# Graph layer on one core: VectorE's work in another order, edge features split a tick earlier, and twenty instead of ten tiles of gathered rows

## The chip, the cores and the metric

The kernel runs on one NeuronCore of a Trainium2 chip. The metric is the device time of one execution in microseconds. TensorE (PE in the profile, its weight loads PEld), VectorE (DVE), ScalarE (ACT), GpSimd (POOL) and SyncE (SP) each work through a queue of their own, and wait on semaphores for each other. All instructions and their order are written out by hand; no scheduler moves them.

## The reference

Two message passing layers over 2500 nodes and 80,000 edges, sorted by destination, with 256 features a node. Layer 0 sums, per destination, a matrix chosen by the edge's type times the source's row, and normalises. Layer 1, where the change lies, is cut here to what is computed:

```python
ei   = concatenate([x[src], edge_attr], -1)          # 256 + 64 features for each of 80000 edges
core = maximum(ei @ W1 + b1, 0.0) @ W2 + b2
gate = sigmoid(ei @ Wg + bg)
agg  = segment_sum(gate * core, dst)                 # 2500 nodes
out  = layernorm(agg + x) * gamma + beta
x    = layernorm(x + out)                            # all in float32
```

## The kernel before

Edges are handled in tiles of 128, five tiles (`GROUP`) to a group, 125 groups. Layer 0 takes the first 840 us or so and is not touched. At its end ScalarE has written a table to HBM: for each node, its row times the upper part of `W1` and of `Wg`, with the biases, 512 values. Layer 1 then needs, for an edge, the table's row of its source plus the product of its 64 edge features.

Layer 1 goes by *ticks*. One tick starts a *chunk* of two tiles (`WIDE`), 313 chunks in all. Ten ticks (`PER`) make a *quad* (four groups, twenty tiles); in the code `k` is the tick in its quad (0 to 9), `i` the quad, and `chunk_at(k, i, lag)` is the chunk that was started `lag` ticks ago. A helper `ticks` unrolls ten ticks at a time and loops over quads. The stages of chunk u are:

- GpSimd gathers the two tiles of table rows into the ring `rows` (L417), one indirect DMA a tile. The ring has ten tiles before, so the gather of a chunk waits for `msg` of the chunk five before it, which last reads those slots (L415). The node indices come through `src_slot`, two slots, loaded by SyncE (L368).
- SyncE loads 640 edges' features into `edge_f` (L363), twice, into partitions 0 to 63 and 64 to 127. ScalarE copies them to `edge_r`, rounded to TensorE's fast float32 format (`split_hi`, L530), and VectorE writes the rounding error into the lower half (`split_lo`, L1107, two instructions a group). Both buffers have two slots (`q`, the group's parity).
- TensorE, in tick u: transposes the gathered rows of chunk u into PSUM (`turn_rows`, L820); multiplies the edge features of chunk u+1 (`edge_products`, L803 to L809), after it has waited for that group's `edge_split`, and for `h_lo` and the gates of chunk u-1, whose banks it overwrites; and makes the second product of chunk u-1 (`second_product`, L834 to L836), after its `h_lo` and after ScalarE has put `b2` into the bank (L597). Once in a quad, in tick 1, it sums twenty tiles of messages by destination (`sums`, L775, 40 short matmuls).
- ScalarE, in tick u: relu of the transposed chunk, rounded, `h_hi` (L583); sigmoid of the gates (L592); `b2` into the bank of chunk u (L597); in four ticks of ten a `split_hi`.
- VectorE, in tick u before: `msg` of chunk u-2 (gate times core, L1182); the gates' pre-activation of chunk u (L1196, called *gates add* below); the rounding error `h_lo` of chunk u (L1199); in four ticks `split_lo`, in four a one-hot matrix of destinations (L955), and once a quad four additions of the turned sums to `sumT1` (L1172), whose offsets are read into registers by `bases_of` (L1146).

From quad 12 on (`BEAT0`) a *beat* of one tile of 125 output nodes runs beside each quad: `stage_sums`, `turn_sums`, `variance_of_sums`, `deviation` (a Sqrt on ScalarE, L549, for which the function table is loaded and afterwards, for the Sigmoid, loaded again), `scale_and_shift`, `norms`, `residual`, `variance_of_residual`. `beat_at(k, beat, when)` puts each in one tick: `when` counts ticks from the beat's start, so 11 is tick 1 of the next quad. The functions end in a drain after the last chunk, where the last node tile is done with nothing beside it.

Every engine meets its part of a tick in the order of the code, so an instruction that waits holds all behind it on its engine.

Of the kernel before, what the change touches and what calls it, by code (L numbers as in the profile page):

```python
# [12 lines left out]
P = 128  # L13
GROUP = 5
# [12 lines left out]
def build(nc, x, xT, src, dst, etype, edge_T, basis, comp, loop_w, bias0,  # L27
# [24 lines left out]
    with ctx:  # L52
# [89 lines left out]
        rows = sb("rows", [P, 2 * GROUP, 2 * D])  # L142
# [29 lines left out]
        src1_in = [sem(f"src1_in{q}") for q in range(2)]  # L172
        edge_in = [sem(f"edge_in{q}") for q in range(2)]
        edge_hi, edge_split = sem("edge_hi"), sem("edge_split")
        row_in = [sem(f"row_in{q}") for q in range(2 * GROUP)]
# [135 lines left out]
        def row_slots(u, ten):  # L311

            at = ten * WIDE % (2 * GROUP)
            return at, slice(at, at + width_of(u))
# [4 lines left out]
        def row_count(ten, it):  # L319

            return 16 * (2 * it + ten // GROUP + 1)
# [21 lines left out]
        def _(sp):  # L343
# [30 lines left out]
            for q in range(2):  # L374
                load_edges(q, q, 0)
            sp.wait_ge(xb_out, 16 * NT)
            with sp.Fori(1, NT + 1) as i:
                for q in range(2):
                    load_edges(q, 2 * i + q, i)
                load_nodes(i - 1)  # L380
            with sp.Fori(NT + 1, PAIRS) as i:
                for q in range(2):
                    load_edges(q, 2 * i + q, i)
            load_edges(0, G - 1, PAIRS)
# [4 lines left out]
        def _(pool):  # L389
# [19 lines left out]
            def gather_rows(q, g, i):  # L409
                pool.wait_ge(src1_in[q], 16 * (i + 1))  # L410
                settle(pool)
                for j in range(GROUP):
                    ten = q * GROUP + j
                    if ten % WIDE == 0 and not (static(g) and g < 2):
                        pool.wait_ge(msg_ready, GROUP * i + ten // WIDE - (GROUP - 1))  # L415
                        settle(pool)
                    pool.indirect_dma_start(  # L417
                        out=rows[:, ten, :], out_offset=None, in_=h_table,
                        in_offset=bass.IndirectOffsetOnAxis(ap=src_slot[:, q, j:j + 1], axis=0)
                    ).then_inc(row_in[ten], 16)  # L420

            rounds(pool, 2, gather_rows)

        @block.scalar
        def _(act):
# [142 lines left out]
            def layer1(windows):  # L569
# [7 lines left out]
                def tick(k, i, beat):  # L577
# [21 lines left out]
                    at = group_at(k, i, -3, 0)  # L599
# [42 lines left out]
        def _(pe):  # L642
# [124 lines left out]
            def layer1(windows):  # L767
# [21 lines left out]
                def edge_products(k, i, lag):  # L789
# [8 lines left out]
                    at, _ = row_slots(u, ten)  # L798
# [41 lines left out]
                def tick(k, i, beat):  # L840
# [47 lines left out]
        def _(dve):  # L888
# [242 lines left out]
            def residual(beat):  # L1131

                dve.wait_ge(z_normed, beat + 1)
                dve.tensor_tensor(f_z[0:T, :], f_z[0:T, :], gamma_bc[0:T, :], ALU.mult).then_inc(gammas_in, 1)
                dve.wait_ge(gammas_in, beat + 1)
# [17 lines left out]
            def layer1(windows):  # L1153
                split_lo(0, 0, 0)
                split_lo(0, 0, 1)
                dve.wait_ge(sum1_begun, NT)
# [18 lines left out]
                def tick(k, i, beat):  # L1175
                    if at := chunk_at(k, i, 2):
                        u, ten, it = at
# [6 lines left out]
                    if windows == 1 and (at := quad_at(k, i, 5)):  # L1184
                        bases[:] = bases_of(*at)
                    added = [(at[0], four, bases[four]) for lag in (6, 5)
                             if windows == 1 and (at := quad_at(k, i, lag))
                             for four in range(2 * (lag - 5), min(at[1], 2 * (lag - 4)))]
                    if at := chunk_at(k, i, 0):
# [6 lines left out]
                        dve.tensor_tensor(gates, by_edge(2, u, ten), gates, ALU.add).then_inc(pre_ready, 1)  # L1196
                        dve.wait_ge(hi_ready, u + 1)
# [44 lines left out]
                def whole(beat):  # L1242
                    variance_of_sums(beat)
                    scale_and_shift(beat)
                    residual(beat)
# [3 lines left out]
                if windows == 1:  # L1249
                    whole(NT - 1)  # L1250
# [47 lines left out]
```

## Time and profile before

| | us |
|---|---|
| runs, median (lowest to highest of 3) | 1914.11 (1913.61 to 1914.72) |
| the profiled execution's own time | 1911.64 |
| its span in the trace | 1909.7 |
| TensorE busy (matmuls) | 1561.4, 82% |
| TensorE weight loads | 1420.1, 74% |
| VectorE busy | 1148.7, 60% |
| ScalarE busy | 760.0, 40% |
| GpSimd busy | 1213.3, 64% |

The shares are over two layers with different limits, so they are not to be read as one. The page's forty slices show the border at slice 18: up to there TensorE is busy six or seven tenths of the time, and GpSimd, which issues the gathers, seven; behind it TensorE stands at nine tenths and ten, VectorE at seven and ScalarE at six. A matmul's busy time is its length in the pipeline, so a busy TensorE is not at its peak; only the places where the trace says that it was idle, and for whom, are time that it certainly lost. The distances between the same instruction in successive ticks or quads give the pace.

### The profile page before, as it was taken

How to read it: one execution, taken by the hardware profiler on the slowest of the kernel's cores; microseconds unless marked ns; L12 is line 12 of the kernel's file. 1: busy time of each engine (PE TensorE's matmuls, PEld its weight loads, DVE VectorE, ACT ScalarE, POOL GpSimd, SP SyncE). 2: the span in 40 equal slices, each digit the busy share in tenths (PEclk: the TensorE clock that was granted, in tenths of full speed). 3: DMA queues.
4: the chain of work that ended last, by engine and by line, in shares of the span. 5: the costliest groups of instructions: out<-in, count | busy, mean ns of one | idle time of the engine just before them, and what ended most of it. 6: DMA issues, size and time to landing. Idle time of an engine off the chain costs nothing.

```text
span 1909.7 us, 38332 instructions
## 1 busy us (share of the span) xinstructions
PE 1561.4 (82%) x12004; PEld 1420.1 (74%) x12004; DVE 1148.7 (60%) x2503; ACT 760.0 (40%) x1307; POOL 1213.3 (64%) x1257
## 2 busy tenths in 40 slices
PE   4667677768567766769999999999999998999996
PEld 3656666656566665659898989988888888888886
DVE  5444344444434434437777777777777777777776
ACT  3000000000000000026565656666677667676675
POOL 7777777777777777726565655655555555555552
PEclk9788788798888788879999999999999999999998
DMA  5344344344344434447777777767677676776763
GB/s 161 105 117 116 111 118 120 110 116 119 106 118 119 114 111 117 123 117 216 210 216 208 215 213 205 214 195 198 185 200 198 188 197 189 197 201 190 198 192 94
DMA packets 155531, 307.35 MB, mean 161 GB/s; under 512 B 66257, under 2 KB 76702, under 8 KB 155458
## 3 DMA queue, kind: packets, MB, share of 16 engines
q0 software_dynamic: 80000, 245.84, 44.9%
q1 hardware_dynamic: 59032, 44.85, 9.8%
q10 hardware_dynamic: 16426, 15.82, 2.8%
q8 instruction: 30, 0.49, 0.1%
q14 instruction: 43, 0.35, 0.1%
HBM read 296.15 MB, written 10.24 MB: 160 GB/s over the span
## 4 chain that ended last, share of the span: by engine, by line
POOL 32%; issue 22%; PE 21%; DVE 14%; DMA 5%; ACT 3%; DVEq 2%; POOLq 0%; ACTq 0%; SPq 0%
POOL x_rows L402 31%; DVE edge_r L1107 4%; PE bank L775 4%; DMA rows<-node_table,src_slot 4%; DVE rows L1196 3%; PE bank L803 3%; DVE h_lo L1199 3%; PE bank L836 3%; PE bank L834 3%; PE bank L835 3%; PE bank L820 2%; POOL rows L417 2%; DVEq L1146 1%; PE bank L809 1%; PE bank L808 1%
## 5 line engine op out<-in xcount | busy, mean ns | idle before, releaser
L417 POOL DMA_INDIRECT rows<-node_table,src_slot x625 | 594.7, 952 | 474.2 <-DVE msg L1182 256.7
L402 POOL DMA_INDIRECT x_rows<-in_x,src_slot x625 | 615.7, 985 | 193.9 <-issue 189.5
L704 PE MATMUL bank<-whot,x_rows 128*128 128x128 f32 x2500 | 411.7, 337 | 246.4 <-DMA x_rows<-in_x,src_slot 231.8
L704 PEld LDWEIGHTS bank<-whot,x_rows 128*128 128x128 f32 x2500 | 389.5, 247 | 286.7 <-issue 175.2
L834 PE MATMUL bank<-w_hi,h_hi 128*128 128x256 f32 x1250 | 348.1, 279 | 1.0 <-ACT bank L597 1.0
L836 PE MATMUL bank<-w_hi,h_lo 128*128 128x256 f32 x1250 | 348.2, 279 | 0.0
L835 PE MATMUL bank<-w_lo,h_hi 128*128 128x256 f32 x1250 | 347.8, 278 | 0.0
L1182 DVE TENSOR_TENSOR msg<-rows,bank 128x512 f32<-128x512 f32 x313 | 214.3, 685 | 160.0 <-PE bank L775 100.4
L592 ACT ACTIVATE rows<-rows 128x512 f32<-128x512 f32 x313 | 197.7, 631 | 173.8 <-DVE rows L1196 171.0
L997 DVE TENSOR_TENSOR sumT<-sumT,bank 128x256 f32 x125 | 52.8, 422 | 347.2 <-PE bank L704 332.9
L583 ACT ACTIVATE h_hi<-bank 128x512 fp32r<-128x512 f32 x313 | 185.8, 593 | 182.7 <-PE bank L820 180.6
L1196 DVE TENSOR_TENSOR rows<-bank,rows 128x512 f32<-128x512 f32 x313 | 213.8, 683 | 41.6 <-issue 18.4
L803 PE MATMUL bank<-edge_r,we_hi 128*128 128x256 f32 x626 | 189.1, 324 | 60.5 <-DVE edge_r L1107 50.0
L834 PEld LDWEIGHTS bank<-w_hi,h_hi 128*128 128x128 f32 x1250 | 235.4, 188 | 1.4 <-issue 1.4
L1199 DVE SCALAR_TENSOR_TENSOR h_lo<-bank,h_hi 128x512 fp32r<-128x512 f32 x313 | 213.1, 681 | 37.5 <-ACT h_hi L583 37.2
L836 PEld LDWEIGHTS bank<-w_hi,h_lo 128*128 128x128 f32 x1250 | 235.6, 189 | 0.0
L835 PEld LDWEIGHTS bank<-w_lo,h_hi 128*128 128x128 f32 x1250 | 235.4, 188 | 0.0
L820 PE MATMUL bank<-ident,rows 128*128 128x128 f32 x1250 | 194.1, 275 | 13.7 <-DMA rows<-node_table,src_slot 13.6
L597 ACT ACTIVATE bank<-b_bc 128x512 f32<-128x512 f32 x313 | 182.6, 583 | 0.0
L803 PEld LDWEIGHTS bank<-edge_r,we_hi 128*128 128x128 f32 x626 | 118.7, 190 | 80.0 <-issue 54.0
L820 PEld LDWEIGHTS bank<-ident,rows 128*128 128x128 f32 x1250 | 142.0, 140 | 31.8 <-DMA rows<-node_table,src_slot 18.8
L803 PE MATMUL bank<-edge_r,we_lo 128*128 128x256 f32 x626 | 161.7, 281 | 0.0
(99 smaller groups left out, 1920.3 us busy)
## 6 DMA issues: line engine op xcount, KB each, us to landing
edge_f<-in_edge_T SPq DMA_DIRECT2D x250, 160.0 KB
x_rows<-in_x,src_slot POOLq DMA_INDIRECT x625, 2.8
rows<-node_table,src_slot POOLq DMA_INDIRECT x625, 5.4
node_table<-table_s ACTq DMA_DIRECT2D x20, 250.0 KB
src_slot<-in_src SPq DMA_DIRECT2D x250, 2.5 KB, 1.8
xT_s<-in_xT ACTq DMA_DIRECT2D x20, 125.0 KB
x_beta_rows<-xb_s ACTq DMA_DIRECT2D x20, 125.0 KB
f_xb<-x_beta_rows SPq DMA_DIRECT2D x20, 125.0 KB
```

Source lines behind the costliest of these rows:

```text
L402: pool.indirect_dma_start(out=x_rows[:, q * GROUP + j, :], out_offset=None, in_=x, in_offset=bass.IndirectOffsetOnAxis(ap=src_slot[:, q, j ...
L417: pool.indirect_dma_start(out=rows[:, ten, :], out_offset=None, in_=h_table, in_offset=bass.IndirectOffsetOnAxis(ap=src_slot[:, q, j:j + 1 ...
L592: act.activation(gates, gates, ACT.Sigmoid).then_inc(gate_ready, 1)
L704: last = pe.matmul(bank[5 + slot][:, c * NB * WIN:(c + 1) * NB * WIN], x_rows[:, q * GROUP + j, c * P:(c + 1) * P], whot[:, slot, j, :, :] ...
L803: pe.matmul(bank[ten % 2][:, c * 2 * P:(c * 2 + width) * P], part[:, c * P:(c + 1) * P], edges, start=(c == 0 and part is we_hi), stop=Fal ...
L820: last = pe.matmul(bank[ten % 2][:, to:to + P], rows[:, at + j, c * P:(c + 1) * P], ident[:, :], is_transpose=True, start=False, stop=(j = ...
L834: pe.matmul(to, hi, w2_hi[:, c, :], start=False, stop=False, skip_group_check=True)
L835: pe.matmul(to, hi, w2_lo[:, c, :], start=False, stop=False, skip_group_check=True)
L836: last = pe.matmul(to, lo, w2_hi[:, c, :], start=False, stop=(c == C - 1), skip_group_check=True)
L1182: dve.tensor_tensor(msg[:, msg_slots(u, ten), :], rows[:, row_slots(u, ten)[1], D:2 * D], by_edge(4, u, ten), ALU.mult).then_inc(msg_ready, 1)
L1196: dve.tensor_tensor(gates, by_edge(2, u, ten), gates, ALU.add).then_inc(pre_ready, 1)
L1199: dve.scalar_tensor_tensor(out=h_lo[:, half, :, 0:wide], in0=pre_turned(u, ten), scalar=0.0, in1=h_hi[:, half, :, 0:wide].bitcast(F32), op ...
```

## The change

There are two parts.

1. **VectorE's order, and the edge features.** In a tick the gates add of chunk u comes ahead of `msg` of chunk u-2. `split_hi` and `split_lo` are each a tick earlier against the chunk that needs them (lag -3 to -4 and -2 to -3). The one-hot matrices come a tick later (2 to 3), the four additions in ticks 6 and 8 in place of 4 and 5. The parts of a beat lie in other ticks: staging at 9 (was 6), turning at 10 (7), variance of the sums at 11 (8), `deviation` at 11 (9), `scale_and_shift` at 13 (10), `norms` at 14 (11), the scaling by gamma at 15 and the addition of the residual at 20 (both 12), its variance at 21 (13). TensorE's turning of sums waits for the variance of the sums of the beat, VectorE's additions for `z_normed`, `norms` for the turned sums. In the drain the last but one node tile's residual and its variance are now done after the loop.
2. **The rings.** `rows` has twenty tiles, one slot for each tile of a quad, and a gather waits for `msg` of the chunk ten before it. `src_slot` and its semaphores use four slots. SyncE's and GpSimd's loops go by four groups.

```diff
-        rows = sb("rows", [P, 2 * GROUP, 2 * D])
+        rows = sb("rows", [P, QUAD * GROUP, 2 * D])
...
-            def load_edges(q, g, i):
+            def load_edges(four, it):
+                g, q = QUAD * it + four, four % 2
                 if not (static(g) and g < 2):
                     sp.wait_ge(edge_split, 2 * (g - 1))
                 for half in range(2):
                     sp.dma_start(edge_f[half * DE:(half + 1) * DE, q, :],
                                  edge_T[:, bass.ds(g * GE, GE)]).then_inc(edge_in[q], 16)
-                if not (static(g) and g < 2):
+                if not (static(it) and it == 0):
                     for j in range(GROUP):
-                        sp.wait_ge(row_in[q * GROUP + j], 16 * i)
-                sp.dma_start(src_slot[:, q, :], src[g, :, :]).then_inc(src1_in[q], 16)
+                        sp.wait_ge(row_in[four * GROUP + j], 16 * it)
+                sp.dma_start(src_slot[:, four, :], src[g, :, :]).then_inc(src1_in[four], 16)
...
-                    ten = q * GROUP + j
-                    if ten % WIDE == 0 and not (static(g) and g < 2):
-                        pool.wait_ge(msg_ready, GROUP * i + ten // WIDE - (GROUP - 1))
+                    at = four * GROUP + j
+                    if at % WIDE == 0 and not (static(it) and it == 0):
+                        pool.wait_ge(msg_ready, PER * it + at // WIDE - (PER - 1))
...
-                    at = group_at(k, i, -3, 0)
+                    at = group_at(k, i, -4, 0)
                     if at and not (static(at[0]) and at[0] < 2):
                         split_hi(at[1], at[2])
...
-                        if (m := beat_at(k, beat, 6)) is not None:
+                        if (m := beat_at(k, beat, 9)) is not None:
                             act.wait_ge(sum1_added, QUAD * i)
                             stage_sums(m)
-                        if (m := beat_at(k, beat, 9)) is not None:
+                        if (m := beat_at(k, beat, PER + 1)) is not None:
                             deviation(m)
-                        if (m := beat_at(k, beat, PER + 1)) is not None:
+                        if (m := beat_at(k, beat, PER + 4)) is not None:
+                            act.wait_ge(sum1_turned, i)
                             norms(m)
...
                     if windows == 1 and (at := quad_at(k, i, 4)):
+                        if (m := beat_at(k, beat, PER + k)) is not None:
+                            if static(i) and i == QUADS and k > 4:
+                                pe.wait_ge(z_normed, m + 1)
+                            else:
+                                pe.wait_ge(fstats_ready[0], m + 1)
                         turn(at[0], at[1] * WIN)
-                    if windows == 1 and (m := beat_at(k, beat, 7)) is not None:
+                    if windows == 1 and (m := beat_at(k, beat, PER)) is not None:
                         turn_sums(m)
...
                         gates = rows[:, slots, D:2 * D]
                         dve.tensor_tensor(gates, by_edge(2, u, ten), gates, ALU.add).then_inc(pre_ready, 1)
+                    if at := chunk_at(k, i, 2):
+                        weigh_messages(*at)
+                    if at := chunk_at(k, i, 0):
+                        u, ten, it = at
                         dve.wait_ge(hi_ready, u + 1)
...
-                    if at := group_at(k, i, -2, 0):
+                    if at := group_at(k, i, -3, 0):
                         split_lo(at[0], at[1] % 2, 0)
                         split_lo(at[0], at[1] % 2, 1)
                     if windows == 1:
-                        if at := group_at(k, i, 2, 0):
+                        if at := group_at(k, i, 3, 0):
                             g, four, it = at
                             spread(four, g, it, None)
-                        for s, four, base in added:
-                            add(s, four, base, QUAD * s + four)
+                        early, late_two = (5, 6) if static(i) and i == QUADS else (7, 9)
+                        if at := quad_at(k, i, early):
+                            bases[:] = bases_of(*at)
+                            if (m := beat_at(k, beat, PER + k)) is not None:
+                                dve.wait_ge(z_normed, m + 1)
+                            for four in range(min(at[1], 2)):
+                                add(at[0], four, bases[four], QUAD * at[0] + four)
+                        if at := quad_at(k, i, late_two):
+                            for four in range(2, at[1]):
+                                add(at[0], four, bases[four], QUAD * at[0] + four)
...
-                        if (m := beat_at(k, beat, 8)) is not None:
+                        if (m := beat_at(k, beat, 2 * PER + 1)) is not None:
+                            variance_of_residual(m)
+                        if (m := beat_at(k, beat, PER + 1)) is not None:
                             variance_of_sums(m)
-                        if (m := beat_at(k, beat, PER)) is not None:
+                        if (m := beat_at(k, beat, PER + 3)) is not None:
                             scale_and_shift(m)
-                        if (m := beat_at(k, beat, PER + 2)) is not None:
-                            residual(m)
-                        if (m := beat_at(k, beat, PER + 3)) is not None:
-                            variance_of_residual(m)
+                        if (m := beat_at(k, beat, PER + 5)) is not None:
+                            scale_by_gamma(m)
+                        if (m := beat_at(k, beat, 2 * PER)) is not None:
+                            add_residual(m)
```

What stands in a row on VectorE in tick 0 of the loop over quads with beats, before. L1182 is `msg`, L1196 the gates add, L1199 `h_lo`, L1107 `split_lo`, L1125 and L1127 `scale_and_shift`; ISA and REGISTER_ALU rows are semaphore and register work.

```order
L1182 TENSOR_TENSOR msg<-rows,bank 128x512
L1193 ISA
L1194 REGISTER_ALU
L1196 TENSOR_TENSOR rows<-bank,rows 128x2x256
L1199 SCALAR_TENSOR_TENSOR h_lo<-bank,h_hi 128x512
L1105 ISA
L1107 TENSOR_TENSOR edge_r<-edge_f,edge_r 64x320 x2
L1124 REGISTER_ALU
L1125 RECIPROCAL f_rstd<-f_std 125x2
L1127 SCALAR_TENSOR_TENSOR f_shift<-f_mv,f_rstd 125x2
```

The same tick 0 after the change, where L1204 is the gates add, L1195 `msg`, L1211 `h_lo`, L965 a one-hot matrix and L1148 the addition of the residual:

```order
L1202 ISA
L1204 TENSOR_TENSOR rows<-bank,rows 128x2x256
L1193 REGISTER_ALU
L1195 TENSOR_TENSOR msg<-rows,bank 128x512
L1211 SCALAR_TENSOR_TENSOR h_lo<-bank,h_hi 128x512
L965 ISA
L965 TENSOR_TENSOR hot<-dst_rel,iota 128x160
L1147 REGISTER_ALU
L1148 ISA
L1148 TENSOR_TENSOR f_z<-f_z,f_xb 125x256
```

The gates add and `msg` have changed places, and the split and the scale have left tick 0.

VectorE in tick 4 of that loop before, from the read of the offsets (TENSOR_LOAD, L1146) to the second of two additions (L1172):

```order
L1146 TENSOR_LOAD base_row
L1146 ISA x8
L1194 REGISTER_ALU
L1196 TENSOR_TENSOR rows<-bank,rows 128x2x256
L1199 SCALAR_TENSOR_TENSOR h_lo<-bank,h_hi 128x512
L955 ISA
L955 TENSOR_TENSOR hot<-dst_rel,iota 128x160
L1172 ISA
L1172 TENSOR_TENSOR sumT<-sumT,bank 128x2x32
L1169 REGISTER_ALU
L1172 ISA
L1172 TENSOR_TENSOR sumT<-sumT,bank 128x2x32
```

And after, in tick 6, with the load at L1158 and the additions at L1186:

```order
L1211 SCALAR_TENSOR_TENSOR h_lo<-bank,h_hi 128x512
L1158 ISA
L1158 TENSOR_LOAD base_row
L1158 ISA x8
L1194 ISA
L1186 TENSOR_TENSOR sumT<-sumT,bank 128x2x32
L1183 REGISTER_ALU
L1186 ISA
L1186 TENSOR_TENSOR sumT<-sumT,bank 128x2x32
```

The load stood between `msg` and the gates add, ahead of `h_lo`; it now stands behind the tick's `h_lo`, two ticks later, in a tick with no split and no one-hot matrix.

ScalarE in tick 9 of that loop before, the last of a turn, with the table load for the Sqrt (L549) near its end; the load for the Sigmoid follows in tick 0 of the next turn:

```order
L583 ACTIVATE h_hi<-bank 128x512
L592 ACTIVATE rows<-rows 128x2x256
L597 ACTIVATE bank<-b_bc 128x512
L530 ACTIVATE edge_r<-edge_f 128x640
L546 REGISTER_ALU
L549 ACT_TABLE_LOAD
L549 ACTIVATE f_std<-f_mv,eps 125x2
```

After, at the end of tick 1 (L534 is the split, L553 the Sqrt) and the start of tick 2 (L587 `h_hi`, L579 the kept sums, L596 the Sigmoid, L601 `b2`):

```order
L534 ACTIVATE edge_r<-edge_f 128x640
L550 REGISTER_ALU
L552 REGISTER_ALU
L553 ACT_TABLE_LOAD
L553 ACTIVATE f_std<-f_mv,eps 125x2
L587 ACTIVATE h_hi<-bank 128x512
L578 REGISTER_ALU
L579 ACTIVATE sum_rows<-bank 128x256
L596 ACT_TABLE_LOAD
L596 ACTIVATE rows<-rows 128x2x256
L601 ACTIVATE bank<-b_bc 128x512
```

The two table loads have moved from ticks 9 and 0 to ticks 1 and 2, the first of them into the tick in which TensorE does the sums.

## Rows read from the trace of the kernel before

**Rows 1.** The busy times of two stretches: PE, PEld, DVE, ACT, POOL, clock, DMA share, GB/s.
```profile
880.00:1170.00 290.00, 279.98 (x2538) 261.82 (x2538) 217.27 (x414) 178.12 (x315) 171.54 (x183) 1.00 0.77 213
1300.00:1800.00 500.00, 456.70 (x4123) 427.07 (x4124) 378.60 (x784) 346.52 (x595) 275.27 (x289) 0.99 0.70 194
```
**Rows 2.** Waits of TensorE, 880 to 1170 us: waiter, releaser, us, times, longest.
```profile
PE bank L820 <- DMA rows<-node_table,src_slot: 5.8, 8, 1.3
PE bank L803 <- DVE edge_r L1107: 4.9, 9, 0.7
```
**Rows 3.** Waits of TensorE, 1300 to 1800 us.
```profile
PE bank L803 <- DVE edge_r L1107: 34.6, 29, 1.8
PE bank L803 <- DVE h_lo L1199: 8.8, 15, 0.6
```
**Rows 4.** Chain that ended last, three of its sums: start, us, what.
```profile
883.27 2.29 PE bank L775 x40
...
1269.99 2.34 PE bank L775 x40
...
1888.25 2.34 PE bank L775 x40
```
**Rows 5.** Timeline of TensorE in one quad: start, us, operation, idle before it.
```profile
1508.75 0.36 PE L803 MATMUL bank<-edge_r,we_hi 128*128 128x256 f32 x1 [1.73 <-DVE edge_r L1107]
...
1526.94 0.36 PE L803 MATMUL bank<-edge_r,we_hi 128*128 128x256 f32 x1 [0.63 <-DVE edge_r L1107]
...
1532.23 0.60 PE L820 MATMUL bank<-ident,rows 128*128 128x128 f32 x4
...
1534.96 0.60 PE L820 MATMUL bank<-ident,rows 128*128 128x128 f32 x4
...
1535.36 0.35 PE L803 MATMUL bank<-edge_r,we_hi 128*128 128x256 f32 x1
...
1536.38 0.28 PE L834 MATMUL bank<-w_hi,h_hi 128*128 128x256 f32 x1
```
**Rows 6.** Timeline of VectorE in the same quad.
```profile
1515.51 0.31 DVE L955 TENSOR_TENSOR hot<-dst_rel,iota 128x160 f32<-128x160 f32 x1
...
1516.66 0.68 DVE L1182 TENSOR_TENSOR msg<-rows,bank 128x512 f32<-128x512 f32 x1
...
1517.86 0.68 DVE L1199 SCALAR_TENSOR_TENSOR h_lo<-bank,h_hi 128x512 fp32r<-128x512 f32 x1
...
1519.49 0.43 DVE L1112 BATCH_NORM_STATS2 f_stats<-f_z 125x6 f32<-125x256 f32 x1
...
1520.17 0.69 DVE L1182 TENSOR_TENSOR msg<-rows,bank 128x512 f32<-128x512 f32 x1
1521.97 0.69 DVE L1196 TENSOR_TENSOR rows<-bank,rows 128x512 f32<-128x512 f32 x1 [1.11 <-issue]
...
1523.41 0.57 DVE L1172 TENSOR_TENSOR sumT<-sumT,bank 128x64 f32 x2
...
1533.50 0.69 DVE L1199 SCALAR_TENSOR_TENSOR h_lo<-bank,h_hi 128x512 fp32r<-128x512 f32 x1
...
1541.07 0.69 DVE L1199 SCALAR_TENSOR_TENSOR h_lo<-bank,h_hi 128x512 fp32r<-128x512 f32 x1 [1.72 <-ACT h_hi L583]
```
**Rows 7.** Timeline of ScalarE in the same quad.
```profile
1538.22 0.72 ACT L530 ACTIVATE edge_r<-edge_f 128x640 fp32r<-128x640 f32 x1
1538.96 1.28 ACT L549 ACT_TABLE_LOAD   x1
...
1541.05 1.28 ACT L592 ACT_TABLE_LOAD   x1
...
1542.88 0.58 ACT L597 ACTIVATE bank<-b_bc 128x512 f32<-128x512 f32 x1
```
**Rows 8.** Timeline of SyncE: a load of edge features.
```profile
1526.90 1.15 SPq L363 DMA_DIRECT2D edge_f<-in_edge_T  x2
```
**Rows 9.** DMA issues of the whole run: median us from issue to landing last.
```profile
rows<-node_table,src_slot POOLq DMA_INDIRECT x625, 5.4
```

More of the change, by code:

```diff
@@ L171, in build @@
         sum1_begun, table_out, xb_ready, xb_out = sem("sum1_begun"), sem("table_out"), sem("xb_ready"), sem("xb_out")
-        src1_in = [sem(f"src1_in{q}") for q in range(2)]
+        src1_in = [sem(f"src1_in{q}") for q in range(QUAD)]
         edge_in = [sem(f"edge_in{q}") for q in range(2)]
         edge_hi, edge_split = sem("edge_hi"), sem("edge_split")
-        row_in = [sem(f"row_in{q}") for q in range(2 * GROUP)]
+        row_in = [sem(f"row_in{q}") for q in range(QUAD * GROUP)]
         z_ready, pre_ready, gate_ready, turned = (
@@ L311, in row_slots, with edge_slots @@
         def row_slots(u, ten):
-            at = ten * WIDE % (2 * GROUP)
-            return at, slice(at, at + width_of(u))
+            return ten * WIDE, slice(ten * WIDE, ten * WIDE + width_of(u))
+        def edge_slots(ten):
+            return ten * WIDE % (2 * GROUP)
         def msg_slots(u, ten):
@@ L319, in row_count @@
         def row_count(ten, it):
-            return 16 * (2 * it + ten // GROUP + 1)
+            return 16 * (it + 1)
         def pre_turned(u, ten):
@@ L372, in load_nodes @@
                              xb_dram[nodes(n), :]).then_inc(xb_in, 16)
-            for q in range(2):
-                load_edges(q, q, 0)
+            for four in range(QUAD):
+                load_edges(four, 0)
             sp.wait_ge(xb_out, 16 * NT)
[L377 to L384, printed above, removed]
+            with sp.Fori(1, NT + 1) as it:
+                for four in range(QUAD):
+                    load_edges(four, it)
+                load_nodes(it - 1)
+            with sp.Fori(NT + 1, QUADS) as it:
+                for four in range(QUAD):
+                    load_edges(four, it)
+            load_edges(0, QUADS)
             sp.wait_ge(out_done, 16 * NT)
@@ L408, in _, with gather_rows @@
             pool.wait_ge(table_out, 16 * NT)
-            def gather_rows(q, g, i):
-                pool.wait_ge(src1_in[q], 16 * (i + 1))
+            def gather_rows(four, g, it):
+                pool.wait_ge(src1_in[four], 16 * (it + 1))
                 settle(pool)
                 for j in range(GROUP):
-                    ten = q * GROUP + j
-                    if ten % WIDE == 0 and not (static(g) and g < 2):
-                        pool.wait_ge(msg_ready, GROUP * i + ten // WIDE - (GROUP - 1))
+                    at = four * GROUP + j
+                    if at % WIDE == 0 and not (static(it) and it == 0):
+                        pool.wait_ge(msg_ready, PER * it + at // WIDE - (PER - 1))
                         settle(pool)
                     pool.indirect_dma_start(
[L418 to L422, printed above, removed]
+                        out=rows[:, at, :], out_offset=None, in_=h_table,
+                        in_offset=bass.IndirectOffsetOnAxis(ap=src_slot[:, four, j:j + 1], axis=0)
+                    ).then_inc(row_in[at], 16)
+            rounds(pool, QUAD, gather_rows)
         @block.scalar
@@ L797, in edge_products @@
                         pe.wait_ge(pre_ready, u - 1)
-                    at, _ = row_slots(u, ten)
+                    at = edge_slots(ten)
                     pair = edge_r[:, :, :].rearrange("p q e -> p (q e)")
@@ L1129, in scale_and_shift, with scale_by_gamma, add_residual @@
                                          op1=ALU.mult).then_inc(fshift_ready, 1)
-            def residual(beat):
+            def scale_by_gamma(beat):
                 dve.wait_ge(z_normed, beat + 1)
                 dve.tensor_tensor(f_z[0:T, :], f_z[0:T, :], gamma_bc[0:T, :], ALU.mult).then_inc(gammas_in, 1)
+            def add_residual(beat):
                 dve.wait_ge(gammas_in, beat + 1)
@@ L1155, in layer1 @@
                 split_lo(0, 0, 1)
+                split_lo(1, 1, 0)
+                split_lo(1, 1, 1)
                 dve.wait_ge(sum1_begun, NT)
@@ L1175, in tick, with weigh_messages @@
                 def tick(k, i, beat):
-                    if at := chunk_at(k, i, 2):
-                        u, ten, it = at
+                    def weigh_messages(u, ten, it):
                         if ten == 0 and not (static(it) and it == 0):
@@ L1183, in tick @@
                                           by_edge(4, u, ten), ALU.mult).then_inc(msg_ready, 1)
[L1184 to L1188, printed above, removed]
                     if at := chunk_at(k, i, 0):
@@ L1244, in whole @@
                     scale_and_shift(beat)
-                    residual(beat)
+                    scale_by_gamma(beat)
+                    add_residual(beat)
                     variance_of_residual(beat)
```

2 lines of the change are left out of this document (added).

## The prediction

> **What bounds the kernel now.** I read the busy times by stretch first, then TensorE's waits in each stretch, then the chain of waits for the pace of quads, and last the timeline of one quad. Layer 0 is not touched, so everything is decided between about 850 us and the end. There TensorE is the bound: [rows 1] give it 279.98 of 290 us in the stretch without beats, and 456.70 of 500 in the one with beats, while VectorE has 217 and 379 and DMA a share of 0.77 and 0.70. The reader is to see in [rows 2, 3] that nearly all of TensorE's idle time has two kinds of releaser: what its edge products need from VectorE (`split_lo`, or `h_lo` of the chunk before), and, without beats only, gathered rows that have not landed. The pace is read from the sums, one set of 40 matmuls a quad, which the chain passes [rows 4]: from 883.27 to 1269.99 there are 12 quads, 32.23 us each; from there to 1888.25 there are 18, 34.35 us each. So a beat costs a quad 2.1 us, though TensorE gets only four small transposes of it. The rest are waits.
>
> **What the waits cost.** Without beats: 5.8 + 4.9 = 10.7 us in 290 [rows 2], 3.7%, or 1.19 us a quad. With beats: 34.6 + 8.8 = 43.4 us in 500 [rows 3], 8.7%, or 2.98 us a quad. Over the lengths of the two stages, 386.7 and 618.3 us [rows 4], that is 14.3 and 53.7 us, 68 us together. This is the most that the removal of waits can bring; TensorE's own work is the same after the change. The floors are 32.23 - 1.19 = 31.04 and 34.35 - 2.98 = 31.37 us a quad, which differ by the beat's own transposes, as they should.
>
> **Part 1, step by step.** How late may VectorE be? In a tick that nothing disturbs TensorE begins its transposes at 1532.23 and its next tick at 1534.96; the edge products that need this tick's `h_lo` begin at 1535.36 [rows 5]. `h_lo` starts at 1533.50 and takes 0.69 [rows 6], so it has 1535.36 - 1534.19 = 1.17 us to spare. A tick is 2.73 us here; with the quad's floor less the 2.3 us of sums it is 2.9 on average.
>
> VectorE's base load in a tick is three instructions 0.60 us apart, 1.80 (`msg` at 1516.66 to `h_lo` at 1517.86 is two of them) [rows 6]. The pair of splits adds 1519.49 - 1517.86 - 0.60 = 1.03. A one-hot matrix with gamma and the residual takes 1516.66 - 1515.51 = 1.15 for all three; a variance 1520.17 - 1519.49 = 0.68; two additions 0.57; the read of offsets 1.11, of which VectorE does nothing [rows 6]. Before, tick 3 has the split and a variance, 3.5 us, tick 4 the offsets, a one-hot matrix and two additions, 3.7 or so, and tick 5 the split and two additions, 3.4: three ticks in a row above 2.9, right after the sums, behind which `msg` had held all of VectorE. That is the 0.63 us at 1526.94 [rows 5] and the `h_lo` waits of 0.6 [rows 3]. After, splits stand alone in ticks 2, 4, 7 and 9: 2.83 each. Ticks 0, 3, 5 and 8 carry less than a split (tick 8, a one-hot matrix and two additions, some 0.8). Tick 1 has two variances, 1.80 + 1.36 = 3.2 us, in a tick that TensorE's sums make 5.1 long. Only tick 6 is over: 1.80 + 1.11 + 0.57 = 3.48, about 0.65 late, under the 1.17 to spare; tick 7 gives nothing back, 8 and 0 do. The whole is about 27.5 us a quad against 31.4. So I cost VectorE's part at nothing, and take all waits on it as gone, with a margin of 1.17 - 0.65 = 0.5 us in tick 7 as the thinnest cover.
>
> The gates add ahead of `msg` lets the sigmoid start while `msg` waits for the sums. It also puts 0.6 us ahead of `msg`, for which ScalarE's `b2` waits, and GpSimd's gathers. `b2` is wanted only a tick later and the gathers have the ring, so nothing is lost there.
>
> The 1.73 us at 1508.75 [rows 5] is another matter: the split came late since `h_lo` before it came late, since `h_hi` stood behind ScalarE's table load [rows 6, 7] (the 1.72 us at 1541.07 is the next quad's). Moving only the split would leave about 0.8 of it. The load for the Sqrt now goes to tick 1: 1.28 us and a Sqrt of two columns, behind a split, in the tick that the sums lengthen by 2.3 [rows 4], so `h_hi` of tick 2 is not held. The load back comes in tick 2, behind `h_hi` and the kept sums. From its start to the end of `b2` it is 1542.88 + 0.58 - 1541.05 = 2.41 us [rows 7]. It starts when `h_hi` is done, at most 1533.50 - 1532.23 = 1.27 us into the tick, as `h_lo` starts then [rows 5, 6], and after a copy of 256 columns, which is under half of the 0.72 us that 640 take [rows 7]: 1.6 + 2.4 = 4.0 us. TensorE's second product wants `b2` 1536.38 - 1534.96 = 1.42 us into the next tick [rows 5], at 2.73 + 1.42 = 4.15. It fits, by 0.15 at least. This is the second thin cover; if it is gone the price is what is missing, once in each quad with beats.
>
> `split_hi` a tick earlier now comes in the same tick as the edge products whose buffer it overwrites. These end 1.42 us into the tick, and ScalarE gets there only after the relu, done at 1.27, and the sigmoid and `b2` behind it: no wait. The new waits of TensorE's turning (on a variance two ticks back) and of VectorE's additions (on `norms` two ticks back) have a tick or more in hand. In the drain the last but one residual and its variance, 1.1 us, move behind the loop, where VectorE waits anyway for the last sums to be staged and turned. Between 0 and 1.1 us; I take 0, as this cover is over 1 us long.
>
> **Part 2.** With twenty tiles a gather may go eight ticks ahead of its use and not three, some 23 us and not 8.5, against a landing of 5.4 [rows 9]. Its index load follows that of the edge features two groups ahead, also about eight ticks. The 5.8 us of row waits go; with beats there are hardly any, so the ring brings 5.8/290 of 387, 7.7 us, and part 1 the other 60. GpSimd is busy 171.54 of 290 [rows 1], so it holds the pace.
>
> **Sum.** 1911.6 of the profiled execution - 68 = 1843.6. The median of the runs lies 2.5 above the profiled time, so 1846 for the median.
>
> **Rivals.**
> *A thin cover is gone* (25%). VectorE in tick 7, or the table load back in tick 2, comes late by as much as a wait of today, 0.6 us [rows 3], once in each of 30 quads: +18, 1864; in the beats alone +11, 1857. For it: margins of 0.15 and 0.5 us are counted from single rows. Against: lateness is given back in the ticks behind.
> *The ring does not help* (5%): rows stay late because DMA is short, not because the gathers start late. DMA's share of 0.77 at a faster pace becomes 0.80 [rows 1]. Then 7.7 us stay, 1854.
> *Slower than before* (5%): the edge features come late. SyncE's load at 1526.90 is used by ScalarE at 1538.22 [rows 7, 8], 11.3 us, with no wait. After the change the way is still four ticks, with the waits gone from them about 10.7. GpSimd's gathers now come in longer runs of up to sixteen tiles ahead, on the same DMA engines. If a load then took over 10.7 + 0.6 of ScalarE's slack, ScalarE would hold `h_hi` and with it TensorE, for the three groups in four whose way doesn't cross the sums, 94 times. At 0.73 us each, a load of 12.0 us, it eats the 68 us; at 13 us the kernel ends at 1846 + 94 x 1.7 = 2006. Against it: the gathers' mean rate is TensorE's pace, so the run ahead builds up once. The Trainium skill, "DMA: Bandwidth & Descriptors", section "Issuing engines are not separate DMA queues", says that the transfers of all engines run on the same 16 DMA engines and interleave. No row here shows how long a load of edge features takes to land; by that rule a deeper ring can lengthen it, which is why this case keeps its 5%.
>
> **Numbers.** The forecast has 63% (its own range 1839 to 1853), the rivals 25, 5 and 5, and 2% is that new waits eat the gain and leave it as it was. A time within 0.2% (4 us, about what runs of this kernel tell apart) of before has these 2% and as much from thin covers that are gone in several ticks at once, 4%; slower has 5%, faster 91%. The range that leaves out two in ten: 1838 to 1866.
>
> **What would show it.** Right: sums 31.0 us apart before 1270 us or so and 31.4 after; no `edge_r` or row releaser among TensorE's waits; ScalarE's table load right behind the sums' start; GpSimd waiting for `msg` with more than six chunks in hand. Wrong: TensorE's second product waiting for ScalarE's `b2` in tick 3; for `h_lo` in tick 8; ScalarE waiting for a DMA ahead of `edge_r`; a quad pace with beats above 32.

## The result, and the profile after

| | before | after |
|---|---|---|
| runs, median (4 each, one chip) | 1913.86 us | 1818.40 us (1816.44 to 1821.94) |
| ratio of after to before | | 0.9504 (95%: 0.9487 to 0.9520) |
| span of the profiled execution | 1909.7 | 1820.0 |
| TensorE busy, all of it | 1561.4 | 1538.6 |
| TensorE weight loads | 1420.1 | 1421.2 |

The kernel is 95 us faster, where 68 were forecast, and 1818 lies outside the range of 1838 to 1866. The busy times of the stretches that [rows 1] show of before are now, with the same columns (engine busy with its number of instructions, clock, DMA share, GB/s):

```profile
880.00:1170.00 290.00, 290.00 (x2715) 277.67 (x2715) 231.91 (x439) 186.70 (x334) 185.39 (x194) 1.00 0.79 224
1300.00:1700.00 400.00, 400.00 (x3724) 383.95 (x3723) 346.07 (x709) 313.78 (x539) 252.18 (x263) 1.00 0.79 223
```

TensorE is busy in all of both. Of its matmuls no wait at all is listed in either stretch; of its weight loads, which are the second column of numbers, one small pause a quad is left, at the sums:

```profile
PEld bank L825 <- issue: 5.4, 13, 0.4
```

The chain of waits passes the sums, start and length, at a pace that hardly moves (the first, the thirteenth and the last of the 31):

```profile
883.90 2.29 PE bank L780 x40
...
1246.95 2.30 PE bank L780 x40
...
1795.88 2.29 PE bank L780 x40
```

So 12 quads take 363.05 us, 30.25 each, and 18 take 548.93, 30.50 each, against 32.23 and 34.35 [rows 4]. The 30 quads give 1004.98 - 911.98 = 93.0 us. The border with layer 0 has moved by 0.6 (883.27 to 883.90), and from the last of these sums to the end it is 24.1 us, not 21.4 [rows 4]: 2.7 us longer. 93.0 - 0.6 - 2.7 = 89.7, the difference of the spans. The runs' medians differ by 5.8 us more, because the profiled execution of before (1911.6) was 2.2 us faster than its median and that of after (1821.9) 3.5 slower; this part is spread between executions and not priced here. The kernels below don't differ in layer 0, yet their first full sums begin between 877.3 and 883.9 us, and the kernel before had medians of 1913.9, 1909.4, 1906.6 and 1909.2 us beside the four sets of runs. Times are therefore compared within a set, and the mechanism is read from the 30 quads in the traces. Of four profiled executions of the changed loop, three took 911.7 to 912.0 us for them and one 909.7.

### The profile page after: what moved, and what is told of

It is laid out like the page before. It is cut to its first block, busy times and chain, and to the rows that moved or that the text cites. A ratio compares the mean times of both kernels' runs of the same rounds, so it can differ in the third digit from the quotient of the medians.

```text
span 1820.0 us, 38028 instructions
## 1 busy us (share of the span) xinstructions
PE 1538.6 (85%) x12004; PEld 1421.2 (78%) x12004; DVE 1153.8 (63%) x2503; ACT 757.0 (42%) x1307; POOL 1221.9 (67%) x1257
## 4 chain that ended last, share of the span: by engine, by line
PE 53%; POOL 33%; issue 12%; DMA 1%; POOLq 0%; DVE 0%; ACT 0%; SPq 0%; DVEq 0%; ACTq 0%
POOL x_rows L406 33%; PE bank L808 8%; PE bank L839 8%; PE bank L841 8%; PE bank L840 8%; PE bank L825 8%; PE bank L780 4%; PE bank L813 4%; PE bank L814 4%; POOL rows L421 1%; PE bank L790 0%; DMA rows<-node_table,src_slot 0%; PE bank L709 0%; DMA node_table<-table_s 0%; PE bank L699 0%
## 5 line engine op out<-in xcount | busy, mean ns | idle before, releaser
L709 PEld LDWEIGHTS bank<-whot,x_rows 128*128 128x128 f32 x2500 | 394.0, 249 | 283.6 <-issue 178.3
L587 ACT ACTIVATE h_hi<-bank 128x512 fp32r<-128x512 f32 x313 | 186.3, 595 | 217.8 <-PE bank L825 217.6
L1195 DVE TENSOR_TENSOR msg<-rows,bank 128x512 f32<-128x512 f32 x313 | 212.3, 678 | 60.1 <-PE bank L780 54.3
L1211 DVE SCALAR_TENSOR_TENSOR h_lo<-bank,h_hi 128x512 fp32r<-128x512 f32 x313 | 214.6, 686 | 40.2 <-ACT h_hi L587 37.9
L1204 DVE TENSOR_TENSOR rows<-bank,rows 128x512 f32<-128x512 f32 x313 | 215.4, 688 | 14.4 <-DMA rows<-node_table,src_slot 8.6
L596 ACT ACTIVATE rows<-rows 128x512 f32<-128x512 f32 x313 | 196.4, 627 | 37.9 <-DVE rows L1204 37.5
L601 ACT ACTIVATE bank<-b_bc 128x512 f32<-128x512 f32 x313 | 186.6, 596 | 0.0
L813 PE MATMUL bank<-we_hi,edge_r 128*128 128x256 f32 x625 | 159.5, 279 | 0.0
L814 PE MATMUL bank<-we_lo,edge_r 128*128 128x256 f32 x625 | 159.1, 278 | 0.0
```

The costliest lines, as they stand in the source:

```text
L709: last = pe.matmul(bank[5 + slot][:, c * NB * WIN:(c + 1) * NB * WIN], x_rows[:, q * GROUP + j, c * P:(c + 1) * P], whot[:, slot, j, :, :] ...
L813: pe.matmul(to, lhs, we_hi[:, D:2 * D], start=True, stop=False)
L814: last = pe.matmul(to, lhs, we_lo[:, D:2 * D], start=False, stop=True)
L1211: dve.scalar_tensor_tensor(out=h_lo[:, half, :, 0:wide], in0=pre_turned(u, ten), scalar=0.0, in1=h_hi[:, half, :, 0:wide].bitcast(F32), op ...
```

## The experiments

Four kernels in one set, beside a kernel before of 1909.39 us.

**The ring alone.** The kernel before with part 2 of the change only, that is with the functions of SyncE and GpSimd and the slots of the changed kernel:

```diff
-        rows = sb("rows", [P, 2 * GROUP, 2 * D])
+        rows = sb("rows", [P, QUAD * GROUP, 2 * D])
...
```

> The kernel before with the twenty tile ring and four index slots alone. What the changed kernel raised: it gained 95 us where TensorE's waits in the trace of before came to 68. Theory H (each pause of TensorE costs about 0.3 us more than the wait that the row shows, since a matmul's modelled length of 0.28 us covers the start of the pause): row waits of 5.8 us, 8 times in 290, scaled to the 387 us without beats are 7.7 us plus 11 x 0.3 = 3.3, so about 1903. Theory P (the prediction's own: a wait costs what its row shows): 1906. Theory C (the ring also changes TensorE's own pace or its clock): clearly below 1895. H and P both expect the waits for edge_r and h_lo unchanged.

Measured: 1901.09 us, ratio 0.9966 (0.9951 to 0.9981), 6.5 us faster than before on that chip. In the 30 quads it is 4.9. The row waits are gone, but the waits for the split that come behind them grew: TensorE waited 8.3 us for it over the first 12 quads, before 6.8. So what H and P both took for granted, that the other waits stay, was wrong. As gains, H expected 11 us, P 8 and C more than 19. The interval reaches from 3.6 to 9.4 us: it holds P's and excludes the other two. This run is therefore no support for H, and the price of a pause has to be settled by the kernels with added lateness below.

**The order alone.** The changed kernel with the ten tile ring, two index slots, and the functions of SyncE and GpSimd of before.

```diff
-        rows = sb("rows", [P, QUAD * GROUP, 2 * D])
+        rows = sb("rows", [P, 2 * GROUP, 2 * D])
...
```

> The changed kernel with the ten tile ring and two index slots of before: part 1 alone. P: the ring is worth the 8 us of row waits seen before, so 1826. H, with a further thought: at TensorE's new pace, and with msg coming 0.6 us later in the tick, gathers have less time in every quad, also in those with beats; at 0.64 + 0.3 us a quad as in the stretch without beats before, 30 quads, 1818 + 28 = 1846, or more. The two differ by 20 us. TensorE's waits should show rows as the only releaser.

Measured: 1862.9 us, ratio 0.9762 (0.9739 to 0.9784): 37 us above P's time and 17 above H's "1846, or more". TensorE's waits in the first 12 quads are of one kind:

```profile
PE bank L825 <- DMA rows<-node_table,src_slot: 16.8, 23, 1.7
```

Without beats this kernel is even slower than before: 12 quads in 389.3 us, against 386.7. So the ring is worth 4.9 us alone and 43.2 on top of the order (955.2 - 912.0 for the 30 quads). GpSimd waited 91.1 us for `msg` here from 880 to 1268 us, against 73.1 before, which fits a `msg` that comes 0.6 us later in the tick and a TensorE that leaves gathers less time; which of the two weighs more was not separated.

**The ring and the earlier splits.**

```diff
-                    at = group_at(k, i, -3, 0)
+                    at = group_at(k, i, -4, 0)
...
-                    if at := group_at(k, i, -2, 0):
+                    if at := group_at(k, i, -3, 0):
```

> The kernel before with the ring and with split_hi and split_lo a tick earlier; order of msg and gates add, one-hot matrices, additions and beats as before. H: all waits without beats go, 12 x 2.0 = 24 us; with beats the wait of 1.73 shrinks to about 0.8 (h_lo behind the table load), 0.63 and its hidden 0.3 go, 0.59 stays: 18 x 1.85 = 33; 1914 - 57 = 1857. P: 14 + 18 x 1.56 = 42, so 1872. In the trace h_lo is the only releaser left, twice a quad.

Measured: 1868.27 us, ratio 0.9780 (0.9757 to 0.9802). The split is no releaser any more, as expected, but two others took its place, in beats:

```profile
PE bank L807 <- DVE h_lo L1205: 20.8, 36, 0.7
PE bank L838 <- ACT bank L601: 10.7, 18, 0.8
```

The second is new: `b2` of a chunk held up once a quad. And without beats a quad takes 31.27 us, not 30.24: `h_lo` waits stay there too. The stage gained 11.5 us, not the 24 expected. The gain of 41 us on that chip is near P's 42 (H had 57), but by luck: P reached it with the waits without beats gone, and they were not.

**And the gates add ahead of `msg`.**

```diff
...
+                        dve.tensor_tensor(gates, by_edge(2, u, ten), gates, ALU.add).then_inc(pre_ready, 1)
                     if at := chunk_at(k, i, 2):
...
```

> The kernel before with the ring, the earlier splits and the gates add ahead of msg; additions, one-hot matrices and beats where they were. Expected by H: VectorE is 0.6 us earlier behind the sums, so the h_lo wait of 0.59 in tick 4 goes too, 0.9 x 18 = 16 less than without, 1841; the wait behind the table load stays once a quad with beats. Rival: the register load of offsets alone makes tick 4 late, the 0.59 stays, 1857, and only moving additions and beats removes it.

Measured: 1857.6 us, ratio 0.9736 (0.9713 to 0.9759). Without beats a quad is at 30.28 us, TensorE without a listed wait, and `b2` is almost gone (0.2 us in all). H expected a gain of 73 us and the rival 57; it is 51.8. With beats two waits a quad stay, as the rival had it:

```profile
PE bank L807 <- DVE h_lo L1207: 29.8, 34, 1.2
```

The 30 quads of these kernels make a staircase: 1005.0 before, 1000.1 with the ring, 968.3 with the earlier splits, 952.9 with the gates add ahead, 912.0 with the additions, one-hot matrices and beats moved. The last step, 41 us, is the largest. It holds the later read of the offsets, the additions, the one-hot matrices and the beats with their table loads together; which of these brings how much was not separated.

**What a wait costs.** Three kernels give VectorE a known lateness, by copies that nothing reads (shown: two copies, tick 8). They form a second set with the kernel on the drain further down, beside a kernel before of 1906.58 us.

```diff
+                    if windows == 1 and k in (8,) and not (static(i) and (i == 0 or i == QUADS)):
+                        for part in range(2):
+                            dve.tensor_copy(spare[:, part, :], we[:, :])
                     if at := group_at(k, i, -3, 0):
                         split_lo(at[0], at[1] % 2, 0)
```

> The changed kernel with two copies of 128x512 on VectorE (about 0.6 us each, to a tile that nothing reads) ahead of the splits of tick 8, in each quad but the first and last: a lateness of known size, to weigh a TensorE wait against what it costs. Both theories: 1.2 us on top of a margin of about 1.2 makes a small wait or none. H: each wait costs 0.3 us more than its row shows; P: what it shows. With one wait of 0.1 to 0.5 us a quad: H 1830, P 1826; with none, 1818.

> As with two copies, but four, 2.4 us in tick 8: the wait is 1.2 us longer than with two, once (or in two parts) a quad, 29 quads. Between the two kernels the time must grow by 29 x 1.2 = 35 us less what VectorE's slack still takes, and the sum of TensorE's waits by as much: a slope of 1 in both theories. H: time added over the changed kernel = sum of the waits shown + 0.3 x their number. P: = sum of the waits shown.

> Four copies in each of ticks 3, 5 and 8: three or more waits a quad. It separates the two terms: by H, the time added less the waits shown is three times that of the kernel with one such tick (about 3 x 29 x 0.3 = 26 us against 9), by P it is nothing in both. A third theory (a constant cost of a quad, not of a wait) expects the same 9 us in both.

Measured: 1824.22, 1848.98 and 1872.07 us. For the 30 quads, from the trace, over the 911.98 us of the changed kernel. *Shown* is the sum of the waits of TensorE's matmuls with their number; *pauses* is how many its weight loads had beyond the one a quad that the changed kernel has too:

| kernel | added us | shown us | pauses | (added - shown) / pauses |
|---|---|---|---|---|
| two copies in tick 8 | 11.2 | 0.9 (5) | 27 | 0.38 |
| four copies in tick 8 | 31.5 | 22.0 (30) | 30 | 0.32 |
| four in ticks 3, 5 and 8 | 55.2 | 32.7 (48) | 74 | 0.30 |
| the kernel before | 93.0 | 64.8 (79) | 97 | 0.29 |
| ring alone | 88.1 | 60.3 (67) | 89 | 0.31 |
| order alone | 43.2 | 27.8 (41) | 52 | 0.30 |
| ring and splits | 56.4 | 38.9 (68) | 78 | 0.22 |
| ring, splits, gates add | 41.0 | 31.1 (37) | 38 | 0.26 |

The last column is near 0.3 us (0.22 to 0.38), and in the kernels with copies the difference grows with the pauses (9.5 us for 30, 22.5 for 74), not with the quads and not with the length of the waits: the theory of a constant cost a quad is out. H as recorded counted the waits shown, and so it gives 14 of the 22.5 us (48 x 0.3) and 1.5 of the 10.3 with two copies. It holds only when the pauses of the weight loads are counted instead, a count that was chosen after the traces were seen. In some rows the granted clock has a part: it read 0.997 in the mean over the 30 quads of before and of the ring alone, and 0.998 with the order alone, against 1.00 in all the others. For before this is about 2.5 us, and 0.26 a pause is left. The prediction's own rule, that a wait costs what is shown, fails in every row. Short pauses are not shown at all: with two copies the matmuls have five waits in 30 quads, the weight loads 27 pauses. In the second stage (quads 13 to 30) of that kernel:

```profile
PEld bank L809 <- DVE h_lo L1212: 5.1, 16, 0.4
```

One wait of before shows where the 0.3 us lie. The transposes of three successive ticks and the wait between the last two (TensorE's timeline, the wait in brackets):

```profile
1055.34 0.60 PE L820 MATMUL bank<-ident,rows 128*128 128x128 f32 x4
...
1058.16 0.60 PE L820 MATMUL bank<-ident,rows 128*128 128x128 f32 x4
1059.40 0.36 PE L803 MATMUL bank<-edge_r,we_hi 128*128 128x256 f32 x1 [0.65 <-DVE edge_r L1107]
1061.84 0.38 PE L820 MATMUL bank<-ident,rows 128*128 128x128 f32 x2
```

The same place of the changed kernel, with no wait:

```profile
1048.58 0.60 PE L825 MATMUL bank<-ident,rows 128*128 128x128 f32 x4
1048.94 0.37 PE L808 MATMUL bank<-edge_r,we_hi 128*128 128x256 f32 x1
```

The tick from 1058.16 takes 3.68 us and an undisturbed one of the changed kernel 2.73, so 0.95 are lost, and the row shows 0.65. The transposes are drawn 0.60 long, but without a wait the edge product begins 0.36 behind their start. So the first 0.24 of the pause look busy. The first edge product is drawn as long with the wait as without (0.36 and 0.37), so it adds nothing. From it to the next tick it is 2.44 us with the wait, and in undisturbed ticks 2.37 or 2.45 in turn, 0.05 more on average behind a pause in this tick of the quad (2.42 against 2.38). Together this is the 0.3. Ahead of a matmul of the products, which begin 0.12 apart and are drawn 0.28 long, the hidden part is 0.16.

**The drain.**

```diff
-                        if (m := beat_at(k, beat, PER + 1)) is not None:
+                        if (m := beat_at(k, beat, PER + (2 if static(i) and i == QUADS else 1))) is not None:
                             deviation(m)
```

> The changed kernel with one edit in the drain only: the Sqrt of the last but one node tile (deviation) stands in tick 2, behind the last chunk's sigmoid and b2, in place of tick 1. After the change the drain from the last full sums to the end took 24.1 us against 21.4 before. Theory: the 2.7 us are the table loads that now stand ahead of the last chunk's sigmoid (1.28 us, TensorE waits 1.4 us for b2 behind it) and ahead of the last Sqrt; with the edit the table is loaded once, and 1.5 to 2.5 us go: 1816.5. Rival: the added residual and variance behind the loop are the cost; then nothing changes.

Measured: 1812.05 us, ratio 0.9497 beside 1906.58. The last stretch, from the last full sums, is 21.1 us.

Three more kernels in a third set, beside a kernel before of 1909.15 us, 5 runs each:

> The changed kernel once more, on the chip and beside the runs of the two kernels that follow, so that differences of a tenth of a percent can be read. Expected: 0.950 of the kernel before; quads 30.24 us without and 30.51 with beats, the drain 24 us.

> The changed kernel with the Sqrt of the last but one node tile in tick 2 of the drain, again, beside the changed kernel on one chip. In its first run the drain was 21.14 us against 24.19. Expected: 3 us less than the changed kernel, all of it behind the last full sums; quads unchanged.

Measured: 1814.08 us (0.9497) and 1812.08 us (0.9492; 0.9467 to 0.9517). By whole runs the two can't be told apart. By the traces the drain is 22.6 and 21.2 us. In the drain of the changed kernel of this set TensorE waits for `b2` behind ScalarE's reloaded table; with the edit this wait is not there:

```profile
1797.32 0.36 PE L839 MATMUL bank<-w_hi,h_hi 128*128 128x256 f32 x1 [1.43 <-ACT bank L601]
```

So the mechanism of the theory holds, at 1.4 us; the 3.0 us of the first pair also hold a chance part: there the last ten matmuls of the sums took 3.99 us in the changed kernel at a granted clock of 0.57, and 2.35 at 1.00 in the set here.

**The table load back.** The same with

```diff
                             deviation(m)
+                            if not (static(i) and i == QUADS):
+                                act.activation(warm[:, :], zero[:, 0:1], ACT.Sigmoid)
```

> The same, and in the loop a Sigmoid of one column behind each beat's Sqrt, so that the table load back stands in tick 1 and not ahead of the sigmoid of tick 2. In the changed kernel tick 3 of a quad with beats takes 3.07 us against 2.94 without, and b2 ends where the second product begins. Theory: b2 comes 0.13 us late there, hidden in the busy time; with the load moved 18 x 0.13 = 2.3 us go, quads with beats at 30.38. Against it: h_hi of tick 2 comes 0.9 us later, under the margin of 1.17 us; if that is wrong TensorE waits for h_lo and the kernel is slower by 0.3 us or more in each of 18 quads, 5 us.

Measured: 1813.72 us (0.9495), not to be told from the others by whole runs. The trace shows what was expected: `h_hi` of tick 2 (L588) now follows the load, with the sigmoid and `b2` at once behind it,

```profile
1486.17 1.28 ACT L621 ACT_TABLE_LOAD   x1
1487.46 0.20 ACT L621 ACTIVATE warm<-zero 128x1 f32<-128x1 f32 x1
1487.57 0.58 ACT L588 ACTIVATE h_hi<-bank 128x512 fp32r<-128x512 f32 x1
...
1488.83 0.60 ACT L602 ACTIVATE bank<-b_bc 128x512 f32<-128x512 f32 x1
```

and quads with beats take 30.37 us, each of them, against 30.51: 18 quads in 546.5 against 548.9, 2.4 us. By the total this is no proof, since the first execution of the drain's edit, with the load not moved, also took 546.6: its quads with beats are of 30.46 or of 30.22 us, the short ones with ticks 5 to 9 all at 2.72, and why is open. What the move gives is read from tick 3, from its transposes to the next. The changed kernel, and then the kernel with the load moved:

```profile
1496.01 0.60 PE L825 MATMUL bank<-ident,rows 128*128 128x128 f32 x4
...
1499.08 0.60 PE L825 MATMUL bank<-ident,rows 128*128 128x128 f32 x4
```

```profile
1488.83 0.60 PE L828 MATMUL bank<-ident,rows 128*128 128x128 f32 x4
...
1491.77 0.60 PE L828 MATMUL bank<-ident,rows 128*128 128x128 f32 x4
```

That is 3.07 and 2.94 us, as expected. In the quads of 30.46 this tick took 3.02, so the load costs 0.08 to 0.13 us a quad. With the 1.4 us of the drain, 3 to 4 us are to be had, an estimate from the traces alone; the runs don't show it.

## Why the prediction was wrong

Point by point:

- *TensorE is the bound and loses time only in waits on VectorE, on the table load and on rows*: right as to who releases it. All listed waits are gone, in both stages.
- *The price of the waits*, 14.3 and 53.7 us, is the step that failed: the term was mis-sized. The change took 23.7 and 69.3 us, 25 more than the sum had. The prediction called the waits shown "the most that the removal of waits can bring", and so put the part of a pause that the rows hide at nothing, without a reason. The waits shown in the 30 quads of before come to 64.8 us. Of the other 28.2, 2.5 are clock: three quads of before took 35.3, 35.0 and 35.0 us at a granted clock of 0.95, 0.97 and 0.98, among neighbours of 34.3 at 1.00. The rest is 0.26 us for each of 97 pauses; the kernels with four copies had 0.30 and 0.32, by which it would be 29 to 31 us and not 25.7, so the sum closes to some 4 us of 93.
- The floors of 31.04 and 31.37 us followed from it. The prediction had the means to see this: a tick without a wait was 2.73 us [rows 5] and the floor gave 2.9 on average, which it set side by side without asking. Without beats the ten undisturbed ticks of the changed kernel, 2.78, 2.94, 2.73, 2.80, 2.73, 2.81, 2.73, 2.80, 2.73 and 5.19, sum to 30.24, and the ticks of before that have no wait are as long (2.77, 2.94, 2.75, 2.82 from 1046.88 on).
- The second column of [rows 1] had it too. Weight loads stood idle 28.2 of 290 us and 72.9 of 500 before, 3.1 and 5.0 us a quad, and 1.3 and 1.2 after: a difference of 1.9 and 3.8 us, as the quads lost (2.0 and 3.8). The Trainium skill, "Trainium Kernel Development and Optimization", section "Performance Expectations", says that matmul busy time is a bad measure of how far a kernel is from its roofline, as matmuls are pipelined, and that the share of weight loads is a good one. The rows agree: with matmuls busy 96.5% of the first stretch, 6% of it was lost.
- *The clock*, at most 6 us: the size held. That the gaps cause the dips is not shown: the clock read 1.00 through the 30 quads of the kernels with 74 and 78 pauses too.
- *VectorE's part costs nothing*: no wait on it is listed in either stage. Its thinnest cover, tick 7, held.
- *The table load back fits by 0.15 us at least*: by the rows it does, and it costs something all the same. In one quad (ScalarE's timeline) `b2` starts at 1496.65 and ends at 1497.23, and the second product begins at 1497.37, as forecast. But tick 3 with beats takes 3.07 us and without 2.94, that matmul is drawn 0.35 long, as the one behind the 1.43 us wait is (0.36, and 0.28 without a wait), and tick 3 is at 2.94 when the load is moved. The load for the Sqrt waited for the variance, which the prediction had not counted, though nothing in the loop waited for it.

```profile
1491.70 1.28 ACT L553 ACT_TABLE_LOAD   x1 [0.68 <-DVE f_mv L1125]
...
1494.81 1.28 ACT L596 ACT_TABLE_LOAD   x1
...
1496.65 0.58 ACT L601 ACTIVATE bank<-b_bc 128x512 f32<-128x512 f32 x1
```

- *The ring brings 7.7 us, part 1 the other 60*: wrong as a division. Alone they bring 4.9 and 49.8 us of the 93, and the other 38 come only with both. The waits of before hid how near the gathers were; the prediction priced the ring at the pace of before, and the new order at no loss for the gathers.
- *The drain costs 0 to 1.1 us, and 0 was taken*: wrong, it was 1.1 to 2.7 by the two profiled executions (22.6 and 24.2 us against 21.5). The table load ahead of the last sigmoid made TensorE wait 1.4 us, against 0.2 for the same `b2` before (the wait for `msg` behind it fell from 1.0 to 0.4), and in the longer of the two the last sums took 1.6 more at the lower clock. The residual behind the loop was not the cost: the edit left it there.
- *Late edge features*, the slow rival: nothing of it. ScalarE has no listed wait for a DMA in the stretches above.

## What to carry to other kernels

Price the pauses of a pipelined engine by the pace of the same stage with and without a pause (or by its weight loads), not by the idle time in the rows: here each pause cost 0.3 us more than shown, and short ones were mostly not shown at all (27 against 5 with two copies). Check a floor against the sum of undisturbed steps in the same trace before believing it. And price a deeper buffer at the pace that the rest of the change brings: this ring was worth 5 us in the old schedule and 43 in the new one.

## What the runs showed of the hardware

- A pause in TensorE's stream of 256 column float32 matmuls costs 0.22 to 0.38 us beyond the idle time listed for it, 0.3 in most kernels: 0.30 and 0.32 where VectorE alone releases it (four copies), 0.30 where DMAs alone do (the order alone).
- ScalarE's table load ahead of a waiting instruction waits with it: 0.68 us in the changed kernel's tick 1.
